# A recurrent stage in which GpSimd weighs four old value rows for the reading from the ninth step on, in place of two

## What was changed

In steps 8 to 15 GpSimd weighs the rows 0 to 3 for the reading, where it weighed rows 0 and 1. The four products go to the whole of `xn`, and `coef_old` has room for four rows. VectorE's reading starts at row 4 in place of row 2, and TensorE adds four old rows at the end of the reading. The update still has two old rows.

```diff
-        OLD_ROWS = xn_flat[:, TILES * D:2 * TILES * D].rearrange("p (t r) -> p t r", r=ROW)
+        FOUR_ROWS = xn_flat.rearrange("p (t r) -> p t r", r=ROW)
+        OLD_ROWS = FOUR_ROWS[:, 2:4, :]
         gram_old = fast("gram_old", [P, 2, BOTH])
-        coef_old = fast("coef_old", [P, 2, BOTH])
+        coef_old = fast("coef_old", [P, 4, BOTH])
...
+        def old_read_chunks(t):
+
+            return 2 if t >= 8 else old_chunks(t)
+
...
         def reading_chunks(t):
-            return sum_chunks(t + 1) - old_chunks(t)
+            return sum_chunks(t + 1) - old_read_chunks(t)
...
             def old_reading(t):
 
-                n = 2 * old_chunks(t)
+                n = 2 * old_read_chunks(t)
                 pool.wait_ge(old_coef, olds_before(t + 1))
                 pool.wait_ge(u_sum, t)
-                pool.tensor_tensor(OLD_ROWS[:, 0:n, :].rearrange("p t (r d) -> p t r d", d=DH),
+                pool.tensor_tensor(FOUR_ROWS[:, 4 - n:4, :].rearrange("p t (r d) -> p t r d", d=DH),
                                    UU[:, 0:n, :].rearrange("p t (r d) -> p t r d", d=DH),
                                    coef_old[:, 0:n, :].unsqueeze(3).to_broadcast([P, n, BOTH, DH]), ALU.mult)\
                     .then_inc(old_read, 1)
...
             def sum_reading(t):
 
                 wait(pe, hs_ready, t)
-                old = old_chunks(t)
+                old = old_read_chunks(t)
...
                     for i in range(2 * old):
-                        row = OLD_ROWS[:, i, :].rearrange("p (c r) -> p c r", c=2)
+                        row = FOUR_ROWS[:, 4 - 2 * old + i, :].rearrange("p (c r) -> p c r", c=2)
...
-                old = 2 * old_chunks(t)
+                old = 2 * old_read_chunks(t)
                 if old:
                     wait(dve, old_read, olds_before(t))
                     dve.tensor_tensor(coef_old[:, 0:old, :], coef[:, 0:old, :], over_time(qsum[:, :], old), ALU.mult)\
```

## The computation

```python
def rec_step(carry, inp):
    R, h = carry
    zt, kt, vt, bt = inp
    q_rec = softmax(h, axis=-1)
    v_old = einsum('bhij,bhj->bhi', R, kt)
    R = R + (bt * (vt - v_old))[..., :, None] * kt[..., None, :]
    h = zt + einsum('bhij,bhj->bhi', R, q_rec)
    return ((R, h), h)
```

## Baseline

| | before |
|---|---|
| median of 3 runs | 1061.85 us (1061.52 to 1066.08) |
| profiled execution, own time | 1060.27 us |
| span of its profile | 1058.5 us |
| TensorE matmul busy | 846.7 us (80%) |
| VectorE busy | 806.6 us (76%) |
| GpSimd busy | 482.6 us (46%) |
| ScalarE busy | 283.7 us (27%) |
| VectorE busy, 640 to 680 us | 39.62 of 40 us |
| GpSimd busy, 640 to 680 us | 35.35 of 40 us |
| granted TensorE clock, 640 to 680 us | 0.87 |

### One profiled run, no edit

The page is one execution under the profiler, slowest core; times in us unless marked ns, Lnnn a source line. Parts: engine busy times, 40 slices in busy tenths (PEclk is TensorE's granted clock), DMA queues, the critical chain, the costliest instruction groups (busy, mean ns, idle before and its releaser), DMA issues. The chain is left out here.

```text
span 1058.5 us, 10621 instructions
## 1 busy us (share of the span) xinstructions
PE 846.7 (80%) x3626; PEld 531.4 (50%) x3626; DVE 806.6 (76%) x1059; ACT 283.7 (27%) x860; POOL 482.6 (46%) x200
## 2 busy tenths in 40 slices
PE   5988999965999067888888898987979797679473
PEld 5987777744444033444444554444535354345362
DVE  0235777756444828778999999999999999997687
ACT  0015766652444034332222112111110110000231
POOL 2000000010000027689999988977969696841101
PEclk9998999996999666788888988988889788999775
DMA  9600000000000000000000000000000000000001
GB/s 130 86 1 2 1 2 1 1 1 1 1 0 0 0 1 0 1 1 1 0 1 0 1 1 0 1 0 1 0 1 0 1 0 1 0 1 0 1 0 30
DMA packets 17618, 7.08 MB, mean 7 GB/s; under 512 B 10012, under 2 KB 17382, under 8 KB 17574
## 3 DMA queue, kind: packets, MB, share of 16 engines
q1 hardware_dynamic: 12960, 5.12, 3.6%
q10 hardware_dynamic: 4390, 1.24, 1.0%
q0 software_dynamic: 224, 0.14, 0.2%
HBM read 5.71 MB, written 0.79 MB: 6 GB/s over the span
## 5 line engine op out<-in xcount | busy, mean ns | idle before, releaser
L699 PE MATMUL ps<-prod,ident 128*128 128x384 f32 x816 | 312.0, 542 | 35.0 <-DVE prod L1321 35.0
L699 PEld LDWEIGHTS ps<-prod,ident 128*128 128x128 f32 x816 | 169.8, 213 | 185.9 <-issue 52.4
L417 POOL TENSOR_TENSOR prod<-keys 128x2304 f32<-128x2304 f32 (+2 forms) x45 | 203.4, 4534 | 57.2 <-DVE ps L1300 56.0
L1321 DVE TENSOR_TENSOR prod<-values,ps 128x1536 f32<-128x1536 f32 (+1 forms) x110 | 177.8, 1627 | 4.5 <-PE ps L699 3.9
L699 PE MATMUL ps<-slowT,xT 64*128 64x486 f32 (+3 forms) x224 | 95.9, 742 | 41.8 <-ACT beta L635 41.0
L425 POOL TENSOR_TENSOR prod<-keys,QE 128x1536 f32<-128x1536 f32 (+3 forms) x40 | 118.4, 2961 | 10.2 <-DVE ps L1334 10.1
L387 POOL MEMSET expert_mask<- 128x3072 f32 x1 | 2.7, 2657 | 226.3 <-DVE h L1184 226.3
L1300 DVE TENSOR_REDUCE ps<-prod 128x72 f32<-128x2304 f32 (+2 forms) x45 | 102.9, 2289 | 3.2 <-POOL prod L417 3.1
L408 POOL TENSOR_TENSOR keys<-exp_qk,relu_qk 128x384 f32<-128x384 f32 x16 | 15.9, 996 | 166.5 <-ACT beta L635 166.5
L549 ACT ACTIVATE probs<-ps,negmax 128x192 f32<-128x192 f32 x192 | 78.0, 419 | 45.0 <-DVE negmax L1155 44.4
L699 PE MATMUL ps<-xn,ident 128*128 128x384 f32 x208 | 73.2, 496 | 2.4 <-POOL xn L444 1.6
(11 more groups left out here) (202 smaller groups left out, 1330.4 us busy)
## 6 DMA issues: line engine op xcount, KB each, us to landing
pixels<-in_x_dram SPq DMA_DIRECT2D x48, 64.0 KB, 7.5
out_dram<-h SPq DMA_DIRECT2D x3, 256.0 KB, 2.6
W_raw<-in_L_ffn_W_dram SPq DMA_DIRECT2D x2, 256.0 KB, 3.9
h<-in_txt_dram ACTq DMA_DIRECT2D x2, 128.0 KB, 9.6
h<-in_txt_dram ACTq DMA_DIRECT2D x1, 256.0 KB, 19.2
W_sb<-in_L_ffn_W_dram SPq DMA_DIRECT2D x1, 256.0 KB, 4.4
tokW_raw<-in_L_tok_W_dram SPq DMA_DIRECT2D x1, 192.0 KB, 3.7
Wq_raw<-in_L_attn_Wq_dram ACTq DMA_DIRECT2D x1, 128.0 KB, 4.7
```

Of the source, the lines that this page charges most:

```text
L417: pool.tensor_tensor(GRAM_ROWS[m % 2][:, 0:n, :], KK[:, 3 * c:3 * c + n, :], by_unit(KK[:, t, :], n), ALU.mult).then_inc(gram_prod, 1)
L699: return pe.matmul(o, lhsT, rhs, start=start, stop=stop)
L1321: dve.tensor_tensor(by_width(SUM_ROWS[m % 3][:, 0:n, :]), by_width(UU[:, first:first + n, :]), over_width(weights[:, first:first + n, :]), ...
```

## Timing with the edit

Change in run time: +4.5%.

| | before | after |
|---|---|---|
| median | 1061.87 us (6 runs) | 1109.95 us (6 runs) |
| lowest to highest | 1060.97 to 1066.08 | 1107.83 to 1114.1 |
| span of the profile | 1058.5 us | 1105.7 us |
| VectorE busy | 806.6 us | 791.8 us |
| GpSimd busy | 482.6 us | 503.2 us |

The changed kernel is slower: the ratio is 1.0451 with a 95% interval of 1.0432 to 1.0471, 48 us more. The forecast was 1094 us, 1086 to 1100: the direction was right, the size too small.

The account below looks back on a forecast made before the run. The old reading through GpSimd and TensorE was taken to bound the steps along with VectorE: 3 x 5.1 (steps 8 to 10) + 3 x 4.6 (11 to 13) + 3.2 (14) + 0.5 (15) = 32.8 us more, 1094 us, range 1086 to 1100.

Parts of the forecast that it names:

- The main cause: Steps 8 to 14, before VectorE's maximum: the old reading is on the path as much as VectorE; steps 8 to 10 grow 5.1 us each.
- VectorE's saving: Steps 8 to 15, ahead of the maximum: one weighing of two rows, 1.75 us, leaves VectorE, which only arrives earlier and waits.
- GpSimd's term: GpSimd's old reading doubles to 3072 elements: an estimated 5.4 us, 2.6 more.
- TensorE's term: TensorE adds four old rows in place of two: some 5.5 us in place of 2.74 to 2.85, 2.7 more.
- The step without a next one: Step 15, where TensorE has the same rows to add: 0.5 us more.
- The way to the other side: GpSimd's old reading begins before the maximum ever waits; eight weighings of 1.75 us leave VectorE's chain: 1048 us; faster by over 0.5%: 0.03.

## Afterwards

### Why the prediction was right in its direction and wrong in its size

The kernel took 1109.95 us in place of 1061.87. The forecast was 1094 us, with a range of 1086 to 1100.

**The main cause was named, and the runs bear it out.** The last link of a step, from GpSimd's weighing of the old rows over TensorE's sum to VectorE's maximum, became longer, and VectorE waits for it. The stretch from the write of `coef_old`, with which VectorE releases the weighing, to that maximum grew by 45.2 us over steps 8 to 14, of the 47.2 us between the two profiled executions. From the fourth step on, the state of a step is complete only when GpSimd has weighed the oldest rows and TensorE, which takes them last, has added them; VectorE's maximum over the state waits for that. In the kernel before, VectorE reached the maximum in the same moment (in step 8 TensorE ended at 627.15 us and the maximum began at 627.44; in later steps it waited up to 1.66 us). The change lengthened both links ahead of this meeting point. With GpSimd's four rows alone, VectorE and TensorE working as before but for a short wait of VectorE, the kernel took 1086.06 us beside 1062.89; with TensorE's four old rows and VectorE's relief alone it took 1085.97. Each costs 23 us, the lower clock of TensorE (below) included, the two one behind the other. With nothing changed but that GpSimd weighs the old rows ahead of a product of 3.4 us that nobody needs yet, the changed kernel took 1076.59 us.

**That VectorE's saving is worth nothing was right.** The prediction said that VectorE, spared 1.75 us a step, would only arrive earlier and wait. Its waits at seven maxima sum to 58.0 us in the changed kernel, and with the weighing put back as useless work it took 1106.97 us, no more than the change.

**GpSimd's term was right.** It was put at 2.6 us a step; the old reading went from 2.78 to 5.36 us.

**TensorE's term was mis-sized, and this is the step that failed.** The prediction took 5.5 us for four old rows in place of 2.74 to 2.85 for two, 2.7 us more, as if TensorE kept its speed. It measured 7.0 to 8.45 us in the seven steps, 51.8 us in all and not 38.5. The reason is the wait that the change itself opened: TensorE has fewer rows to add ahead of the old ones and a longer reading to wait for, so it idled 3.7 to 6.9 us there, where before it idled at most 0.7 us in steps 8 to 10. Its granted clock over the old rows of step 10 was 1.00 before and 0.72 after, with weight loads 0.64 us apart (1.2 GHz) and then 0.32 us (2.4 GHz). When matmuls that nobody uses filled the idle time, the same records took 5.43 us in every step and the kernel 1096.26 us. So the clock is 14 of the 48 us, and the rest agrees with the prediction's sum: 31.5 us more than before in steps 8 to 14 of that run, where the forecast had 32.3. The two levels of the clock, and its fall after idle gaps between groups of matmuls, are also what the Trainium skill tells in "TensorE: Matmul & The Clock Gate", under "HAM oscillation — how this bites in real kernels". In step 10 the trace agrees: 1.00 while TensorE was fed, 0.72 behind 6.62 us of idling. Behind shorter idling than that section's rule has, the clock was low here too: 0.75 behind 2.32 us with the old reading moved ahead. There the measurement decides.

**The step without a next one cost even less than was said.** For step 15 the prediction took 0.5 us, because TensorE has the same number of rows to add there. From `coef_old` to the copy of the last state it was 23.75 us before (959.70 to 983.45) and 23.76 after (1005.99 to 1029.75).

**The way to the other side did not open.** The prediction named one way to a faster kernel, at 1048 us: that GpSimd begin the old reading so early that the maximum never waits. Moving the reading ahead of one product brought 33 us back, but the maxima still waited 2.7 to 4.9 us, and the kernel stayed 1.5% slower than before. Of the 12.7 us that steps 8 to 14 still took over the kernel before, 9.9 fell to steps 8 to 10, where TensorE's four old rows took 7.12 us each time. No version of the changed kernel took the maximum's wait away altogether, so what VectorE's saving would then be worth is not shown.

### What to carry to other kernels

Work moved from the busiest engine to a freer one pays only if the result comes back before the busy engine asks for it: here TensorE's last sum, which waits for GpSimd, ended 0.3 us before the maximum of VectorE, the busiest engine of the stage, and doubling what the two others do in this last link cost 48 us, while the relief of 1.75 us a step brought nothing. Read how far ahead of the consumer the last producer ends, and where in the producer's queue the work stands, before a share is moved. And where a change opens an idle gap ahead of a burst of matmuls, price that burst by rows that ran after a gap, not by rows of the fed engine.

### What the runs showed of the hardware

- TensorE's clock was low behind short idle gaps in the middle of a busy stage. The same 16 matmul records of 384 columns took 5.43 us behind 0.5 to 1.6 us of idling, 7.12 us behind 2.32 us (with the old reading moved ahead), and 7.00 to 8.45 us behind 3.7 to 6.9 us (the changed kernel). Eight of them took 2.85 us behind at most 1.61 us, 4.41 us behind 2.10 us, and 5.49 us behind 3.24 us, at a granted clock of 0.50 (GpSimd's part alone).
- The length of the gap alone does not say what the clock does. Behind the same 2.18 us of idling, twelve records in step 14 took 4.14 us in the kernel before, at a granted clock of 1.00, and 5.83 us with GpSimd's part alone, at 0.69. What else decides is not shown here.
- Useless matmuls made the kernel faster: 5 to 9 in each of seven steps took 14 us off.
- GpSimd's product of 3072 elements a partition took 5.36 us, of 1536 2.78 us and of 768 1.47 us; VectorE's of 1536 took 1.75 us. TensorE's 16 records took 5.43 us at full clock beside GpSimd's products (TensorE's idle time filled) and 5.32 us in step 15, where GpSimd did nothing.
